# Mixture experts split behind attention heads 12 to 14, and the first expert products ahead of the last output product

## What was changed

In the three later attention runs, the loads of the first two groups of experts are issued one head step earlier in the sync queue (ahead of the reload in head 12). ACT makes the high parts of group 0 at the end of head 12 and of group 1's gate and up at the end of head 13, where both were in head 15. GpSimd makes the low part of group 0's gate and up after its work for head 13, once the probabilities of head 13 are scaled, and the low parts of group 0's down and group 1's gate and up once those of head 14 are scaled. PE makes the products of tile 0 with group 0 before it waits for head 15's y and its output product, where it made them after it.

```diff
@@ attention, sync
+        if ahead and ahead.load_pair:
+            ahead.load_pair(sp)
         for h in range(HEADS - LOOP, HEADS - 2):
             reload(h, h % LOOP, h // 2)
@@ attention, tensor
         for h in range(HEADS - LOOP + 1, HEADS):
             step(h, h % LOOP, h // 2)
+        if ahead and ahead.first_products:
+            ahead.first_products(pe)
         pe.wait_ge(y_ready.sem, y_ready.at(HEADS))
@@ attention, scalar
         for h in range(HEADS - LOOP, HEADS - 1):
             head(h, h % LOOP, h // LOOP)
-        if ahead:
+            if ahead and ahead.low_pair and h == HEADS - 4:
+                ahead.first_high(act)
+            if ahead and ahead.low_pair and h == HEADS - 3:
+                ahead.second_high(act)
+        if ahead and not ahead.low_pair:
             ahead.first_high(act)
         exponentials(HEADS - 1)
...
-        if ahead and ahead.second_high:
+        if ahead and ahead.second_high and not ahead.low_pair:
             ahead.second_high(act)
@@ attention, gpsimd
             low_qk(pool, h + 2, c % 2)
+            if ahead and ahead.low_pair and isinstance(h, int) and h == HEADS - 3:
+
+                pool.wait_ge(probs_ready.sem, probs_ready.at(HEADS - 2))
+                ahead.low_pair[0](pool)
...
+        if ahead and ahead.low_pair:
+
+            pool.wait_ge(probs_ready.sem, probs_ready.at(HEADS - 1))
+            ahead.low_pair[1](pool)
         low_wo(pool, HEADS - 1, 1)
@@ mixture
+    def load_pair(sp):
+        for g in range(2):
+            load(sp, g, g)
...
+    def first_products(pe):
+        pe.wait_ge(gu_split.sem, gu_split.at(1))
+        multiply(0, 0, 0)
...
-        pe.wait_ge(gu_split.sem, gu_split.at(1))
-        multiply(0, 0, 0)
+        if not merged:
+            first_products(pe)
...
+    def low_behind(pool):
+        low_down(pool, 0, 0)
+        low_gu(pool, 1, 1)
...
-        if not started:
+        if not started and not merged:
             start.low_first(pool)
-        low_gu(1, 1)
+        if not merged:
+            low_gu(pool, 1, 1)
@@
+    ahead = Ahead(start.load_router, start.route, start.begin_vector, start.choose, start.first_high, second_high,
+                  load_pair=load_pair, low_pair=(lambda pool: low_gu(pool, 0, 0), low_behind),
+                  first_products=first_products)
```

More of the change, by code:

```diff
@@ L1587, in __init__ @@
     def __init__(self, load, route, begin_vector, choose, first_high, second_high=None, load_first=None,
-                 low_first=None, exponent=None, weigh=None):
+                 low_first=None, exponent=None, weigh=None, load_pair=None, low_pair=None,
+                 first_products=None):
         self.load, self.route, self.begin_vector, self.choose = load, route, begin_vector, choose
@@ L1591, in __init__ @@
         self.load_first, self.low_first, self.exponent, self.weigh = load_first, low_first, exponent, weigh
+        self.load_pair, self.low_pair, self.first_products = load_pair, low_pair, first_products
 class MixtureStart:
@@ L1761, in mixture, with load @@
     norm_phase = lambda n: n - (ITEMS - norm.phases + 1) if isinstance(n, int) else -1
+    def load(sp, g, gpar):
+        sp.dma_start(raw[gpar][:], head_rows(experts_dram, g)).then_inc(experts_loaded[gpar].sem, 16)
+    def load_pair(sp):
+        for g in range(2):
+            load(sp, g, g)
     def sync(sp):
-        def load(g, gpar):
-            sp.dma_start(raw[gpar][:], head_rows(experts_dram, g)).then_inc(experts_loaded[gpar].sem, 16)
         if not merged and not started:
@@ L1773, in sync @@
         for g in range(2):
-            if started and g == 0:
+            if merged or started and g == 0:
                 continue
-            load(g, g)
+            load(sp, g, g)
         if table and not started:
@@ L1787, in sync @@
                 sp.wait_ge(down_split.sem, down_split.at(g + 1))
-                load(g + 2, gpar)
+                load(sp, g + 2, gpar)
                 if table:
@@ L1922, in scalar, with low, low_gu, low_down @@
             norm.scalar(act, norm.phases - 1)
-    def gpsimd(pool):
[L1925 to L1939, removed]
-        if not started:
+    def low(pool, columns, high, split, g, gpar):
+        pool.wait_ge(high.sem, high.at(g + 1))
+        nc.gpsimd.tensor_tensor(parts[gpar][1][:, columns], raw[gpar][:, columns],
+                                parts[gpar][0][:, columns].bitcast(FP32), ALU.subtract)\
+          .then_inc(split.sem, 1)
+    def low_gu(pool, g, gpar):
+        if table and not (isinstance(g, int) and g < 2):
+            pool.wait_ge(table.chain.sem, table.chain.at(table.LINKS * (g - 1) + 4))
+        low(pool, slice(0, GU), gu_high, gu_split, g, gpar)
+    def low_down(pool, g, gpar):
+        low(pool, slice(GU, GU + R * D), down_high, down_split, g, gpar)
+    def low_behind(pool):
+        low_down(pool, 0, 0)
+        low_gu(pool, 1, 1)
+    def gpsimd(pool):
+        if not started and not merged:
             start.low_first(pool)
-        low_gu(1, 1)
+        if not merged:
+            low_gu(pool, 1, 1)
         with pool.Fori(0, GROUPS // 2 - 1) as i:
[L1944 to L1948, removed]
+            low_down(pool, 2 * i + 1, 1)
+            low_gu(pool, 2 * i + 2, 0)
+            low_down(pool, 2 * i + 2, 0)
+            low_gu(pool, 2 * i + 3, 1)
+        low_down(pool, GROUPS - 1, 1)
         if norm and norm.with_xm:
@@ L1969, in close @@
             s.close(GROUPS)
-    ahead = Ahead(start.load_router, start.route, start.begin_vector, start.choose, start.first_high, second_high)
+    ahead = Ahead(start.load_router, start.route, start.begin_vector, start.choose, start.first_high, second_high,
+                  load_pair=load_pair, low_pair=(lambda pool: low_gu(pool, 0, 0), low_behind),
+                  first_products=first_products)
     return Stage(close, sync, tensor, vector, scalar, gpsimd), ahead, (added, ITEMS + 1)
```

## The computation

```python
# layer 0 (layer 3 alike, with biases, 8 experts of 256, top 2, gelu, and no rotation of q and k)
q, k, v = (x @ W.T).reshape(B, T, 16, 128)          # q and k rotated
attn = softmax(where(causal, q @ k.T * scale, -inf))
y = (attn @ v).reshape(B, T, 2048) / 3.0 @ Wo.T
logits = x @ router_w.T
rw, sel = top_k(softmax(logits), 4); rw /= sum(rw)
for e in range(32):                                  # experts of 96
    h = silu(x @ gate_w[e].T) * (x @ up_w[e].T)
    out += where(sel == e, rw, 0).sum(-1)[:, None] * (h @ down_w[e].T)
```

## The kernel as it stood

| what | us |
|---|---|
| median of 3 runs (lowest, highest) | 1683.09 (1680.79, 1683.25) |
| the profiled execution: its time, its span | 1679.66, 1676.8 |
| busy PE, DVE, ACT, POOL in that span | 1534.9, 1165.6, 952.9, 704.0 |
| layer 0 item 1, head 14, DVE: neg_max 128x2 at 535.82, two wide probs at 536.21, two narrow probs at 538.67 | 0.17, 0.82, 0.55 |
| the same head: DVE first neg_max to the end of its last scaling, 1.39 us of work for the next head (L1158) inside | 534.45 to 539.22 |
| head 15: the same stretch, without work for a next head | 545.45 to 555.48 |
| head 15, POOL: experts_low L1721 x2 from 545.84, L1928 x1 from 551.71 | 5.21, 3.42 |
| layer 3 item 1, head 13: first neg_max to last scaling | 1559.42 to 1562.69 |
| head 15: the same stretch | 1581.63 to 1588.58 |
| head 15, POOL: experts_low L1721 x2 from 1581.55, L1928 x1 from 1585.90 | 3.59, 2.34 |
| layer 3 item 0, head 15, POOL: experts_low L1721 x2, L1928 x1 | 3.58, 2.50 |
| ACT copies of experts: gate and up, down, in layer 0 | 1.47, 0.83 |
| the same in layer 3 | 1.05, 0.61 |
| PE clock granted, 520 to 531, 543 to 556, 556 to 565 | 1.00, 0.82, 0.69 |
| PE clock granted, 1569 to 1581, 1581 to 1594 | 1.00, 0.74 |
| PE transposes x10 of head 14, layer 0 item 1 | 1.31 |

### Its profile

The page is one execution under the profiler, slowest core; times in us unless marked ns, Lnnn a source line. Parts: engine busy times, 40 slices in busy tenths (PEclk is TensorE's granted clock), DMA queues, the critical chain, the costliest instruction groups (busy, mean ns, idle before and its releaser), DMA issues. The chain is left out here.

```text
span 1676.8 us, 26441 instructions
## 1 busy us (share of the span) xinstructions
PE 1534.9 (92%) x8400; PEld 1213.5 (72%) x8400; DVE 1165.6 (70%) x2620; ACT 952.9 (57%) x2076; POOL 704.0 (42%) x686
## 2 busy tenths in 40 slices
PE   6999989979999798999989988979998997999898
PEld 4777779957877798555535546668887885888787
DVE  5888866658888667899889964446667344666733
ACT  6667656846665466676476532246655444666543
POOL 5999943333221234099639760122122222222222
PEclk9999999999999899999999989899999998999999
DMA  3212122111112121150050000011112112111121
GB/s 123 88 61 80 66 95 94 36 55 35 50 50 83 60 95 61 41 189 1 1 204 27 0 7 5 3 58 42 50 34 76 57 38 71 51 41 44 66 66 42
DMA packets 34333, 98.36 MB, mean 59 GB/s; under 512 B 6388, under 2 KB 11256, under 8 KB 32072
## 3 DMA queue, kind: packets, MB, share of 16 engines
q1 hardware_dynamic: 33064, 90.95, 16.2%
q0 software_dynamic: 1184, 6.37, 1.1%
HBM read 96.12 MB, written 1.18 MB: 58 GB/s over the span
## 5 line engine op out<-in xcount | busy, mean ns | idle before, releaser
L921 POOL TENSOR_TENSOR head_low<-head,head_high 128x512 fp32r<-128x512 f32 x64 | 81.8, 1277 | 451.6 <-ACT head_high L911 450.8
L1928 POOL TENSOR_TENSOR experts_low<-experts,experts_high 128x1536 fp32r<-128x1536 f32 (+3 forms) x56 | 126.5, 2260 | 251.9 <-ACT experts_high L1878 95.8
L1305 ACT ACTIVATE probs<-banks,neg_max 128x512 f32<-128x512 f32 (+3 forms) x256 | 133.6, 525 | 59.0 <-DVE neg_max L1188 53.4
L2473 POOL TENSOR_TENSOR rings<-du,bc_rows 128x512 f32<-128x512 f32 x124 | 155.7, 1279 | 20.9 <-DMA bc_rows<-bc_rows 14.4
L2399 DVE TENSOR_TENSOR_SCAN banks<-banks,rings 128x512 f32<-128x512 f32 x128 | 155.9, 1220 | 3.0 <-POOL rings L2473 2.0
L1570 DVE SCALAR_TENSOR_TENSOR hidden<-banks,weight,act_out 128x96 f32<-128x96 f32 (+1 forms) x192 | 62.7, 367 | 127.2 <-ACT act_out L1538 127.1
L1538 ACT ACTIVATE act_out<-banks 128x256 f32<-128x256 f32 (+2 forms) x112 | 47.4, 423 | 174.4 <-PE banks L225 174.2
L2191 PE MATMUL banks<-rings,ident 128*128 128x512 f32 x256 | 126.2, 607 | 16.5 <-DVE rings L2422 16.2
L225 PE MATMUL banks<-experts_high,xnT_high 128*128 128x384 f32 (+1 forms) x384 | 139.8, 364 | 1.0 <-PEq L187 1.0
L225 PE MATMUL banks<-experts_low,xnT_high 128*128 128x384 f32 (+1 forms) x384 | 138.1, 360 | 0.0
L225 PE MATMUL banks<-experts_high,xnT_low 128*128 128x384 f32 (+1 forms) x384 | 138.1, 360 | 0.0
(11 more groups left out here) (305 smaller groups left out, 4739.6 us busy)
## 6 DMA issues: line engine op xcount, KB each, us to landing
head<-in_heads SPq DMA_DIRECT2D x64, 384.0 KB, 3.1
experts<-in_experts SPq DMA_DIRECT2D x16, 1152.0 KB, 5.3
bc_rows<-bc_rows SPq DMA_DIRECT2D x30, 512.0 KB, 6.1
experts<-in_experts SPq DMA_DIRECT2D x16, 768.0 KB, 4.3
values<-in_values SPq DMA_DIRECT2D x32, 256.0 KB, 3.2
coef<-in_spline_coef POOLq DMA_DIRECT2D x8, 768.0 KB, 4.7
idx<-in_lut_idx SPq DMA_DIRECT2D x16, 134.0 KB, 2.1
x<-in_x SPq DMA_DIRECT2D x2, 512.0 KB, 4.5
```

Source lines behind the costliest of these rows:

```text
L1305: last = nc.scalar.activation(prob_tile(i), score_tile(i), ACT.Exp, bias=neg_max[:, i:i + 1], scale=QK_SCALE, accum_out=row_sum[:, i:i + 1])
L1928: nc.gpsimd.tensor_tensor(parts[gpar][1][:, columns], raw[gpar][:, columns], parts[gpar][0][:, columns].bitcast(FP32), ALU.subtract)\
L2473: nc.gpsimd.tensor_tensor(inflow[:, step % INFLOWS], du[:, c], B_of(n), ALU.mult)\
```

## A guess before measuring

The prediction took PE's wait for DVE's scaled probabilities in head 15 of each touched run as the bound. Its terms, 14.0 + 6.2 + 4.2 - 1.0 = 23.4 us, gave 1660 us, range 1654 to 1669.

## On the chip

Change in run time: -1.4%.

| what | before | after |
|---|---|---|
| median of 4 runs, us (lowest to highest) | 1681.94 (1675.81 to 1683.25) | 1652.03 (1649.09 to 1659.88) |
| ratio after / before (95% interval) | | 0.9855 (0.9831 to 0.9879) |
| profiled execution: time, span | 1679.66, 1676.8 | 1653.79, 1651.9 |
| first neg_max of head 15 to last scaling: layer 0 item 1, layer 3 item 0, layer 3 item 1 | 10.03, 6.84, 6.95 | 3.27, 3.27, 3.27 |
| first neg_max of head 15 to PE's turn of the mixture's tile 0, the same three | 24.28, 18.60, 18.44 | 12.93, 12.40, 12.43 |

The kernel is faster by 1.45% (1.2 to 1.7%). The two medians by themselves divide to 0.9822, outside that interval. How the ratio weighs the runs isn't known; against 1677.28 us, the median of 21 later executions of the kernel before, 1652.03 is 0.985.

The account below looks back on a forecast made before the run.

Parts of the forecast that it names:

- DVE's softmax in head 15: Head 15's softmax falls from 10.0 to about 3.4 us in layer 0, 7.0 to 3.3 in each layer 3 run: 14.0 us.
- The step that carried it: In head 15, DVE's two-column neg_max and scalings and GpSimd's subtractions exclude each other; one-column neg_max and PSUM operations don't stretch.
- The clock: Head 15's transposes and the work behind: PE keeps its clock, about 3 us in layer 0, 1.6 per layer 3 run, 6.2 in all.
- The products in the wait for y: Products of tile 0 fill PE's wait for y in layers 0 and 3: 1.4 us each, 4.2 in all.
- The price in heads 13 and 14: Layer 0: ACT's copy delays head 13's exponentials 0.7 us, GpSimd may touch head 14's neg_max by 0.5; together about 1 us.
- The way to the other side: Moved subtractions stall heads 13 and 14 as much as head 15, ACT's copies delay exponentials: about 1690 us; slower given 0.02.

## Looking back

### Why the prediction was right

The main cause of the gain is that GpSimd's subtractions for the experts no longer run while DVE scales the probabilities of head 15, for which PE waits. Moving the loads and splits alone, with the order of the products left as it was, brought the kernel to 0.9903 of the time before (0.9887 to 0.9920); the whole change brings it to 0.9855. Putting GpSimd's subtractions alone back into head 15 brought the kernel to 0.9987 (0.9972 to 1.0002) and stretched DVE's work there from 3.27 to 9.35 us in layer 0 and to 6.61 us in each layer 3 item.

- *Forecast and outcome.* The forecast was 23.4 us less, so 1660 us, with a range of 1654 to 1669. The medians fell by 29.9 us, to 1652.03, 2 us below the range; but the four runs of before span 7 us and those of after 11 us. Part of that miss is the base: the forecast started from 1683.09 us, the median of three runs, and 21 later runs of the same kernel have 1677.28. The ratio 0.9855 of 1683.09 us is 1658.7 us (1655 to 1663), and the three transitions in the profiled executions give 23.6 us less 0.5.
- *DVE's softmax in head 15, said to fall by 14.0 us.* It fell by 6.76 + 3.57 + 3.68 = 14.0 us. The step that carried it, that two-column maxima and scalings wait for GpSimd while one-column maxima and work on PSUM don't, held in every run: with GpSimd's subtractions put back into head 15, the one-column neg_max took 0.15 us beside them and the two-column one 1.81.
- *The clock, said to give back 6.2 us.* The mechanism was right and the size fair. Where PE idled 6.96 us before the transposes its granted clock had fallen (0.60 in the stretch behind), and these took 2.40 us; with otherwise useless matmuls in that gap, and DVE and GpSimd as slow as before, the clock stayed at 1.00, the transposes took 1.31 us, and 2.8 + 1.3 + 1.0 = 5.1 us was saved. This run took 0.9964 of the time before (0.9944 to 0.9984). In layer 3 that is 1.0 to 1.3 us per item where 1.6 was forecast; there PE, once fast, waits 0.51 us for DVE's probsT_low, which comes behind the router's choice. Seen from the other side the term is larger: with only GpSimd's subtractions put back into the changed kernel, the transposes took 2.40 us again and the time from the last scaling to the turn of tile 0 grew by 2.9 + 1.9 + 1.6 = 6.4 us. So the clock and the order of the products aren't independent terms: the price of the clock is 5.1 us where the wait for y is still there, and 6.4 where products fill it. The Trainium skill, page "TensorE: Matmul & The Clock Gate", Part 1, says that the engine runs at 1.2 GHz when idle and at 2.4 GHz when kept busy; the nearly doubled time of the transposes (2.40 us against 1.31) agrees with it.
- *The products in the wait for y, said to give 4.2 us.* That wait, 1.46 us in layer 0 and 1.61 in layer 3, is down to at most 0.17 us. The time from the last scaling to the turn of tile 0 is 4.5 us shorter than in the run with PE kept busy (9.66, 9.13, 9.16 against 11.41, 10.50, 10.51), which fits. The three terms measured this way, 14.0 + 5.1 + 4.5, are the 23.6 us of the transitions. With the products alone moved, the kernel took 0.9984 of the time before (0.9968 to 1.0000): on its own the term is at the edge of what the times can show.
- *The price in heads 13 and 14, said to be 1 us.* It was 0.5 us, all in layer 0: from head 12's first neg_max to head 15's 34.44 us against 33.92, and in layer 3 the same as before within 0.02. As forecast, ACT's 2.3 us copy holds up head 13's exponentials (DVE idle 0.78 us for them) and GpSimd stretches a neg_max of head 14 to 0.52 us; the piece that does it is its subtraction for Wo, which the expert piece ahead of it moved back.
- *The way to the other side, stalls moved into heads 13 and 14.* It didn't happen because GpSimd waits for the scalings of head 14. Without those waits head 14's wide scalings took 5.45 us in layer 0, 10 us was lost over the three runs of attention, and the kernel took 0.9939 (0.9916 to 0.9962) of the time before: still faster, but less than half the gain is left.

Left open: some 2 us of the profiled difference lie outside the stretches that the change touches (2.5 us before layer 0's head 12, a little the other way later). No run tells why; in six profiles of kernels that are alike in that part, layer 0's head 12 starts up to 4.5 us apart.

### What to carry to other kernels

When VectorE instructions of one kind take several times their usual duration in one place, look at GpSimd's timeline there before blaming the semaphores: work that is off the critical path by its dependences can be on it by what it shuts out. Give GpSimd's long instructions the stretch right behind VectorE's SBUF-to-SBUF scalings, with a wait that holds them until then, and check every stage that TensorE waits on, not only the last one: here a stall that moved from head 15 into head 14 was paid in full there too (4.6 us of stall in layer 0 cost 6.1 us, the fallen clock included). Price a removed TensorE wait twice, once as the wait and once as the clock that TensorE loses by it, and where a wait can't be removed, fill it with work that is due anyway.

### What the runs showed of the hardware

- Where DVE's scalings and two-column maxima meet GpSimd's subtractions, the two take turns instruction by instruction, and DVE pays. The 128x512 and 128x384 scalings (0.82 us as a pair) took 5.41 us beside two GpSimd subtractions. In the run in which GpSimd doesn't wait for the scalings, the first of the pair took 1.96 us, about GpSimd's 128x768 piece, and the second the rest of 5.45 us, about its 128x1536 piece (3.46 us). GpSimd's own pieces hardly change: 8.76 us for three beside stalled DVE work (the third, which starts while a scaling still runs, 3.60), 3.46 + 5.23 us in the changed kernel.
- What is hit is narrow. A 128x1 neg_max took 0.15 us beside GpSimd, a 128x2 one up to 2.50. In layer 3 of the changed kernel, DVE's subtractions out of PSUM (L1147, 0.75 us) ran beside GpSimd's at their usual duration. The Trainium skill, page "VectorE: DVE Perf Modes", section "Mode 2×_2P", says that fp32 tensor_scalar in SBUF reads through both of VectorE's SBUF read ports and that PSUM operands can't; its page "GPSIMD Engine Reference" lists in the specifications that the SBUF interfaces are shared with VectorE, with contention in such a mode. The rows agree; what the 128x1 form does differently no run here shows.
- The loss by PE's clock can't be told from the wait alone. After 4.15 and 4.23 us of idle time in layer 3 it was 1.3 and 1.0 us, after 6.96 in layer 0 2.8. With the same 6.96 us of wait in layer 0, the eight matmuls behind took 3.60 us in one run and 2.32 in another. In the run in which GpSimd doesn't wait for the scalings, head 15's transposes in layer 3 item 1 took 2.39 us behind only 0.58 us of idle time, and 1.31 in item 0 behind the same 0.58. Such terms vary by a microsecond or more.
